# Four transformer layers on eight cores: the last attention job's maxima in four sets instead of two, GpSimd's products one by one, and an adapted plan

## The chip, the cores and the metric

The kernel runs on all 8 cores of one Trainium2 chip, with no traffic between them. The two batches of 512 tokens are split so that cores 0 to 3 each compute batch 0 and cores 4 to 7 batch 1. Every core computes the first two layers for all 512 tokens of its batch; from the last attention's query on it computes only its own 128 tokens. The time is the device time of the slowest core. Before the change it was 233.11 us, the median of 3 runs (232.76 to 242.53).

## What is computed

Four layers act on x (2 x 512 x 128), each modulated by a condition vector (shift, scale and gate from a small matrix).

- Layer 0: rms norm, attention with 16 heads of 8 (q and k normed and turned by positions), then silu(h w1) * (h w3) w2.
- Layer 1: layer norm, causal attention inside the 512 tokens, then a gelu mlp of 512.
- Layer 2: layer norm, attention of 16 query heads over 4 key heads (no mask), then a gelu mlp of 512.
- Layer 3: no attention; gelu(n w1) w2, then a gelu mlp of 256.

Each softmax is exact in the sense of the reference, which takes away the row maximum:

```
scores = einsum('bgrqk', q, k) * (1.0 / sqrt(HD))
a = softmax(scores)                 # exp(s - max s) / sum
x = x + g1 * (a v) @ wo.T
```

## The kernel before, in words

**Jobs.** An attention job is one tile of 128 queries of one layer. JOBS holds nine: four of layer 0, four of layer 1, and job 8, the core's own tile in layer 2. The work after an attention (output projection, norms, mlp, next projections) is done in chains (CHAINS); job 8 feeds chain 8, the tail of the kernel, in which nothing else is left to do.

**A job has two phases.** In the first, for each of the 16 heads, TensorE multiplies 128 queries with the keys into one of three smax banks (L1132) and VectorE takes the row maximum from it, negated (L929, into nmax). The heads are in two sets of eight. When a set is done (max_parts), VectorE splits its eight columns into a high and a low bf16 part (L941, L942, nmax_parts), TensorE turns them into rows (L1144), ScalarE copies them to SBUF (L731, max_rows) and SP sends them by DMA (L595) into rows 62 to 65 of the query operand qx. There the keys have ones, so the product of the second phase comes out with the maximum already taken away.

In the second phase a tick is one group of four heads and one key tile: TensorE writes transposed scores into one of two st banks (L1161 for layers 0 and 1, L1156 for layer 2), ScalarE takes the exponential (L714, probs), TensorE multiplies with the values into o_acc (L1181; pv). Job 8 has 16 ticks. The first tick of a group waits for the DMA of its set (max_loaded). When all are done ScalarE copies o_acc out (L722), TensorE transposes it (L1228, fold) and VectorE divides (L1063, L1064).

**Order.** Each stage has a point in a plan written out by hand (START_AT, CHAIN_AT, MAX_AT, TICK_AT, REP_AT, REP_START). make_plan sorts the stages by point, ties by rank, into one list ORDER, and each engine issues its share of the list in that order, waiting on semaphores. So a stage that waits holds back everything behind it on its engine. HEAT names stages after which TensorE multiplies constants into a free st bank (L1221), to no use for the result.

**Around the change.** HEAD_ORDER takes heads in the order 8, 0, 9, 1, 10, 2, 11, 3 (set 0: groups 0 and 2), then 12, 4, ... 15, 7 (set 1: groups 1 and 3). The ticks of job 8 alternate between the two groups of a set. The keys and queries of layer 0 are laid out by rep stages (L1301 on TensorE, L760 and L762 on ScalarE), before the first maximum.

**GpSimd** folds the gates into the weights once for each layer: gated(l) multiplies wout (L637), wdown (L640, two to four tiles) and one or two biases (L644). gated(0) waits for the first set of maxima (nmax_ready, 1); the other three only for their gates and weights, so that in GpSimd's order they follow gated(0) directly. GpSimd further takes x plus bias (L652), the power -1/2 of the norms (L661) and the causal mask of the probabilities (L690).

Of the kernel before, what the change touches and what calls it, by code (L numbers as in the profile page):

```python
# [128 lines left out]
]  # L129
TICK_BATCH = 2  # L130
FOLD_LAG = [6, 4, 2, 4, 5, 7, 4, 4, 4]
# [3 lines left out]
    2: [184, 185, 187, 187, 189, 190, 190, 193],  # L135
    3: [222, 223, 225, 229],
    4: [243, 251, 252, 266],
    5: [366],
    6: [382],
    7: [390, 392, 396],  # L140
# [15 lines left out]
   
# [57 lines left out]
def make_plan():  # L214
# [14 lines left out]
    for j, at in enumerate(MAX_AT):  # L229
        for i, h in enumerate(HEAD_ORDER):  # L230
            put(at[i], "max", j, h)
            if i % MAX_HEADS == MAX_HEADS - 1:
                put(at[i] + 2, "max_parts", j, i // MAX_HEADS)
                put(at[i] + 4, "max_rows", j, i // MAX_HEADS)
# [1173 lines left out]
```

## Time and profile before

| | |
|---|---|
| median of 3 runs | 233.11 us |
| the profiled execution: its own time | 232.26 us |
| its span on the slowest core (core 4) | 230.5 us |
| spans of the eight cores | 228.3 to 230.5 us |
| TensorE, VectorE, ScalarE, GpSimd busy on core 4 | 195.1, 148.3, 137.7, 47.3 us |

The span is from the first to the last instruction of a core. The profiled execution's own time is 1.8 us above its longest span. An engine's busy time says how much it did, not what the end waits for; for that the chain of waits and the order of time are read. A merged row of several instructions (x6) gives the time from the first's start to the last's end.

### The profile page before, as it was taken

Reading aid. Unit: us, or ns where it says so; the run is one execution under the profiler, and the core shown is the slowest. Engines: PE = TensorE matmul, PEld = TensorE weight load, DVE = VectorE, ACT = ScalarE, POOL = GpSimd, SP = SyncE. Lnnn points to the kernel's source line nnn. Section 1 sums busy time; section 2 is a strip of 40 time slices with the busy share of each in tenths; the row PEclk is TensorE's granted clock in tenths of the full one; section 3 lists DMA queues with packets and bytes.
Section 4 is the critical chain, followed back from the end, with each engine's and each line's share of the span. In section 5 each row is a group of like instructions: output and inputs, shape, how many; then the busy total and the mean of one; then the engine's idle time right before and its main releaser. Section 6 shows DMA issues by size and latency. Waiting matters only on the chain.

```text
span 230.5 us, 6118 instructions; the slowest of 8 cores (228.3 to 230.5 us)
## 1 busy us (share of the span) xinstructions
PE 195.1 (85%) x2386; PEld 132.0 (57%) x2388; DVE 148.3 (64%) x394; ACT 137.7 (60%) x286; POOL 47.3 (21%) x97
## 2 busy tenths in 40 slices
PE   0678998979998999798799899998977889897764
PEld 0578643545655666475586667665746665344643
DVE  4789759998997883554759796784446449801231
ACT  7474663875875757655354576779874561486242
POOL 6564003950001003000023022240331200000121
PEclk9995699997999999999769999999999999999999
DMA  3899421000000000000000000000000000000000
GB/s 66 107 383 292 143 63 37 5 1 3 4 4 1 4 4 5 0 0 3 1 4 1 4 0 6 4 4 0 4 3 0 0 3 0 1 5 3 0 1 11
DMA packets 7326, 6.78 MB, mean 29 GB/s; under 512 B 1837, under 2 KB 6274, under 8 KB 7298
## 3 DMA queue, kind: packets, MB, share of 16 engines
q1 hardware_dynamic: 7298, 6.40, 10.2%
q8 instruction: 19, 0.31, 0.6%
q14 instruction: 9, 0.07, 0.1%
HBM read 5.67 MB, written 0.07 MB: 25 GB/s over the span
## 4 chain that ended last, share of the span: by engine, by line
PE 58%; DVE 22%; ACT 8%; issue 5%; DMA 3%; POOL 1%; SPq 1%; DVEq 0%; ACTq 0%
PE o_acc L1181 11%; DVE nmax L929 10%; PE st L1161 7%; PE spare L1301 7%; PE smax L1132 7%; PE spare L1348 4%; PE st L1221 3%; PE spare L1312 3%; PE spare L1114 2%; PE spare L1228 2%; ACT probs L714 2%; PE spare L1248 2%; DMA qx<-max_rows 2%; DMA wada<-in_wada 2%; PE spare L1263 2%
## 5 line engine op out<-in xcount | busy, mean ns | idle before, releaser
L929 DVE TENSOR_REDUCE nmax<-smax 128x1 f32<-128x512 f32 (+3 forms) x144 | 78.1, 594 | 13.1 <-PE smax L1137 6.7
L714 ACT ACTIVATE probs<-st 128x512 f32<-128x512 f32 x120 | 65.0, 593 | 15.9 <-PE st L1161 11.0
L1132 PE MATMUL smax<-kx,qx 64*128 64x512 bf16 (+3 forms) x144 | 39.7, 360 | 4.3 <-DVE nmax L929 3.8
L1181 PE MATMUL o_acc<-probs,vx 128*9 128x128 f32 x960 | 38.6, 278 | 0.4 <-POOL probs L690 0.4
L1161 PE MATMUL st<-qx,kx 64*128 64x128 bf16 x416 | 32.0, 221 | 1.1 <-ACT probs L714 0.7
L661 POOL TENSOR_TENSOR rstd<-ve,minus_half 128x1 f32<-128x1 f32 (+1 forms) x17 | 10.4, 611 | 109.1 <-DVE ve L897 78.1
L1181 PEld LDWEIGHTS o_acc<-probs,vx 128*9 128x9 f32 x960 | 19.9, 90 | 9.7 <-issue 2.6
L1161 PEld LDWEIGHTS st<-qx,kx 64*128 64x128 bf16 x416 | 20.7, 95 | 7.8 <-ACT probs L714 4.4
L1132 PEld LDWEIGHTS smax<-kx,qx 64*128 64x128 bf16 x144 | 11.9, 94 | 20.8 <-DVE nmax L929 10.3
L760 ACT ACTIVATE kx<-spare,edge 128x512 bf16<-128x512 f32 (+1 forms) x19 | 12.6, 664 | 13.3 <-PE spare L1301 12.5
L1221 PE MATMUL st<-lay_k,ident 128*128 128x256 bf16 x126 | 19.2, 273 | 0.5 <-ACT probs L714 0.5
L1301 PE MATMUL spare<-parts,lay_k 128*128 128x128 bf16 (+2 forms) x112 | 15.9, 274 | 2.4 <-ACT parts L805 1.0
L908 DVE TENSOR_TENSOR x<-spare,x 128x128 f32<-128x128 f32 (+1 forms) x16 | 5.2, 322 | 19.7 <-PE spare L1348 14.1
L690 POOL TENSOR_SCALAR_AFFINE_SELECT probs<-probs 128x512 f32<-128x512 f32 x16 | 9.9, 640 | 37.8 <-ACT probs L714 37.8
L781 ACT ACTIVATE hT<-spare,mod_shift,mod_scale 128x128 f32<-128x128 f32 (+1 forms) x17 | 8.4, 496 | 11.9 <-PE spare L1248 10.3
L1137 PE MATMUL smax<-mask_h,ident_h 64*128 64x128 bf16 x128 | 14.3, 225 | 0.0
L1221 PEld LDWEIGHTS st<-lay_k,ident 128*128 128x128 bf16 x126 | 11.8, 99 | 3.4 <-issue 1.4
L1301 PEld LDWEIGHTS spare<-parts,lay_k 128*128 128x128 bf16 x114 | 8.4, 100 | 7.7 <-issue 1.7
L1248 PE MATMUL spare<-ident,xn 128*128 128x128 f32 x23 | 6.5, 329 | 5.6 <-DVE xn L987 5.1
L1137 PEld LDWEIGHTS smax<-mask_h,ident_h 64*128 64x128 bf16 x128 | 9.9, 98 | 1.9
L1348 PE MATMUL spare<-wdown,hidden 128*128 128x128 f32 (+1 forms) x68 | 9.9, 288 | 1.1 <-ACT hidden L830 0.8
L1063 DVE RECIPROCAL rden<-spare 128x16 f32<-128x16 f32 x9 | 2.3, 252 | 12.9 <-PE spare L1228 12.9
(139 smaller groups left out, 286.8 us busy)
## 6 DMA issues: line engine op xcount, KB each, us to landing
wada<-in_wada SPq DMA_DIRECT2D x3, 384.0 KB, 10.9
row<-in_row_vecs SPq DMA_DIRECT2D x1, 896.0 KB, 9.6
wqkv<-in_wqkv SPq DMA_DIRECT2D x3, 192.0 KB, 8.9
qx<-parts SPq DMA_DIRECT2D x12, 48.0 KB
wup<-in_wup SPq DMA_DIRECT2D x2, 256.0 KB, 6.2
wdown<-in_wdown SPq DMA_DIRECT2D x2, 256.0 KB, 7.6
wup<-in_wup SPq DMA_DIRECT2D x1, 341.0 KB
qx<-max_rows SPq DMA_DIRECT2D x18, 4.0 KB
```

The costliest lines, as they stand in the source:

```text
L661: pool.tensor_tensor(rstd[m % 2][:, 0:n], ve[m % 2][:, 0:n], minus_half[:, 0:n], ALU.pow).then_inc(rstd_ready, 1)
L714: nc.scalar.activation(probs[:, v % PROB_SLOTS, :], st[v % ST_BANKS][:, :], ACT.Exp, scale=SCALE).then_inc(exp_done, 1)
L760: last = nc.scalar.activation(into, here, ACT.Identity, bias=edge[:, :])
L929: nc.vector.tensor_reduce(nmax[:, n % NMAX_SLOTS, c:c + 1], smax[i % MAX_BANKS][:, 0:max_keys(j)], AX.X, ALU.max, negate=True).then_inc(sm ...
L1132: last = mm(smax[i % MAX_BANKS][:, 0:n], qx[l % 2][rows_, h % PLACES, q_slice(j)], kx[l % 2][rows_, k_place(l, h), 0:n], start=True, stop= ...
L1137: last = mm(smax[i % MAX_BANKS][:, n - 128:n], ident_h[rows_, plane, :], mask_h[rows_, plane, :], start=False, stop=i2 == 1)
L1161: last = mm(st[v % ST_BANKS][:, 128 * r:128 * r + 128], kx[l % 2][rows_, p, 128 * kt:128 * kt + 128], qx[l % 2][rows_, p, q_slice(j)], sta ...
L1181: last = mm(o_acc[VW * r:VW * r + HD + 1, 128 * g:128 * g + 128], vx[l % 2][:, H * kt + R * g + r, :], probs[:, v % PROB_SLOTS, 128 * r:12 ...
L1221: mm(st[v % ST_BANKS][:, 0:256], ident16[:, :], lay["k"][:, 0, 0:2, :].rearrange("k p m -> k (p m)"), start=True, stop=True)
L1248: last = nc.tensor.transpose(bank(*s)[:, 128 * t:128 * t + 128], xn[m % 2][:, t, :], ident[:, :])
L1301: last = mm(bank(*s)[:, n * a:n * a + n], lay[side][:, part, p if l < 2 or side == "q" else R * p, :], parts[m % 2][:, part, src:src + n], ...
L1348: last = mm(bank(*s)[:, D * t:D * t + D], hidden[m % 2][0:k, i, 128 * t:128 * t + 128], wdown[l][0:k, i, :], start=i == 0, stop=i == HID_T ...
```

## The change

It has four parts.

**1. Job 8's maxima go in four sets of four heads.** Set 0 is group 0 (heads 0 to 3), then groups 2, 1 and 3. Each set has its own split on VectorE, transpose, copy and DMA, of half the rows. In the list the order of stages is now: maxima 0, 1, (rep), 8, 9, 2, 3, 10, 11; both splits; maxima 4, 5; the transpose of set 0; v; the transpose of set 1; maxima 6, 7; split of set 2; maxima 12, 13; transpose of set 2; first two ticks; maxima 14, 15; split of set 3; two ticks; two pv; transpose of set 3; the rest of the ticks. Before, it was: eight maxima; split; v; 12, 4; transpose; 13, 14, 5, 6; two ticks; 15, 7; two ticks, two pv; split; transpose; the rest.

**2. Job 8's ticks go group by group**: 0, 2, 1, 3 with four key tiles each, instead of alternating between groups 0 and 2, then 1 and 3. Jobs 0 to 7 keep two sets and the alternation.

**3. gated(l) waits for nmax_ready, l + 2**: gated(0) for the second split of the run, gated(1) for the third, gated(2) for the fourth, gated(3) for the fifth. bias(0, 0, 0), the first bias addition, moves behind gated(2) in GpSimd's order.

**4. Plan numbers.** In the start, rep k2 moves behind k1, q1 behind the first two maxima, and k7 behind maximum 5. In layers 1 and 2 some stages change places with a neighbour: in jobs 5 and 6 a few maxima and rep stages, in chains 5 to 7 mid(5, 2), norm(6, 2, 0) and rep(5, 2). HEAT gets one more multiplication at hT(5, 2, 0), four at up(7, 1, 1) and two at max(8, 5). From the last pv of job 8 on the list is the same as before.

```diff
+ALONE = (len(JOBS) - 1,)
+def ticks_of(j, l, t):
+    for k in range(2):
+        kts = range(key_tiles(l, t))
+        for g, kt in [(g, kt) for g in (k, k + 2) for kt in kts] if j in ALONE else [(g, kt) for kt in kts for g in (k, k + 2)]:
+            yield j, g, kt
+SETS = [[(0,), (2,), (1,), (3,)] if j in ALONE else [(0, 2), (1, 3)] for j in range(len(JOBS))]
+def heads_of(groups):
+    return [R * g + r for r in range(R) for g in reversed(groups)]
...
-TICK_AT = [54, 90, 126, 162, 214, 237, 276, 305, 406]
+TICK_AT = [54, 90, 126, 162, 214, 237, 276, 305, 410]
...
-    [395, 395, 398, 398, 398, 398, 399, 399, 403, 403, 405, 405, 405, 405, 408, 408],
+    [395, 395, 398, 398, 398, 398, 399, 399, 401, 401, 405, 405, 408, 408, 411, 411],
...
+PARTS_LAG = [2, 2, 2, 2, 2, 2, 2, 2, 1]
+ROWS_LAG = [2, 3, 2, 2, 2, 2, 2, 2, 2]
...
-    ('k', 0): 30, ('q', 0): 32, ('k', 1): 35, ('k', 2): 23, ('k', 3): 42, ('k', 4): 26, ('q', 1): 35, ('k', 5): 43,
-    ('k', 6): 40, ('k', 7): 47,
+    ('k', 0): 30, ('q', 0): 32, ('k', 1): 35, ('k', 2): 37, ('k', 3): 42, ('k', 4): 26, ('q', 1): 39, ('k', 5): 43,
+    ('k', 6): 40, ('k', 7): 49,
...
-    (('zeros', 1), 8), (('gated', 0), 62), (('bias', 0, 0, 0), 62), (('bias', 1, 0, 0), 80), (('gated', 1), 62),
+    (('zeros', 1), 8), (('gated', 0), 62), (('bias', 0, 0, 0), 66), (('bias', 1, 0, 0), 80), (('gated', 1), 62),
...
                 pool.wait_ge(gates_ready, l // 2 + 1)
-                if l == 0:
-
-                    pool.wait_ge(nmax_ready, 1)
+
+                pool.wait_ge(nmax_ready, l + 2)
...
-                    sp.dma_start(qx[JOBS[j][0] % 2][MAX_ROW0:MAX_ROW0 + 2 * MAX_ROWS, R * k:R * k + R, q_slice(j)],
-                                 max_rows[:, n % 2, :]).then_inc(max_loaded[n % 2], 16)
+                    sp.dma_start(qx[JOBS[j][0] % 2][r0:r0 + MAX_ROWS * len(groups), p:p + R, q_slice(j)],
+                                 max_rows[0:MAX_ROWS * R * len(groups), n % 2, :]).then_inc(max_loaded[n % 2], 16)
...
                     if kt == 0:
-                        n = MAX_PARTS[(j, g % 2)]
+                        n = MAX_PARTS[(j, set_of(j, g))]
                         pe.wait_ge(max_loaded[n % 2], 16 * (n // 2 + 1))
```

## Rows read from the trace of the kernel before

**Rows 1.** The page: the chain of work that ended last, by engine and line.
```profile
PE 58%; DVE 22%; ACT 8%; issue 5%; DMA 3%; POOL 1%; SPq 1%; DVEq 0%; ACTq 0%
PE o_acc L1181 11%; DVE nmax L929 10%; PE st L1161 7%; PE spare L1301 7%; PE smax L1132 7%; PE spare L1348 4%; PE st L1221 3%; PE spare L1312 3%; PE spare L1114 2%; PE spare L1228 2%; ACT probs L714 2%; PE spare L1248 2%; DMA qx<-max_rows 2%; DMA wada<-in_wada 2%; PE spare L1263 2%
```

**Rows 2.** The cores view: span and mean granted TensorE clock of two cores.
```profile
core 4: 230.5 us, clock 0.956
...
core 6: 230.2 us, clock 0.956
```

**Rows 3.** Order of time, core 4, 41 to 74 us: start, length, engine, line, idle before.
```profile
42.12 0.17 DVE L942 TENSOR_TENSOR nmax_parts<-nmax,nmax_parts 128x8 bf16<-128x8 f32 x1
...
47.48 1.68 DVE L942 TENSOR_TENSOR nmax_parts<-nmax,nmax_parts 128x8 bf16<-128x8 f32 x1
...
48.28 0.86 POOL L644 TENSOR_TENSOR bias_g<-row,gates 128x128 f32<-128x128 f32 x2
...
49.22 0.22 PE L1144 MATMUL spare<-ident,nmax_parts 128*16 128x128 bf16 x1 [1.11 <-DVE nmax_parts L942]
...
73.82 0.70 POOL L661 TENSOR_TENSOR rstd<-ve,minus_half 128x2 f32<-128x2 f32 x1 [24.68 <-DVE ve L894]
```

**Rows 4.** Order of time: cores 0, 3, 6 (third split); cores 0, 3, 4 (job 0's o_sb).
```profile
46.54 1.71 DVE L942 TENSOR_TENSOR nmax_parts<-nmax,nmax_parts 128x8 bf16<-128x8 f32 x1
...
47.08 1.44 DVE L942 TENSOR_TENSOR nmax_parts<-nmax,nmax_parts 128x8 bf16<-128x8 f32 x1
...
47.46 1.47 DVE L942 TENSOR_TENSOR nmax_parts<-nmax,nmax_parts 128x8 bf16<-128x8 f32 x1
...
51.92 0.60 ACT L722 ACTIVATE o_sb<-o_acc 128x512 f32<-128x512 f32 x1 [0.83 <-PE o_acc L1181]
...
52.20 0.60 ACT L722 ACTIVATE o_sb<-o_acc 128x512 f32<-128x512 f32 x1 [0.84 <-PE o_acc L1181]
...
53.77 0.60 ACT L722 ACTIVATE o_sb<-o_acc 128x512 f32<-128x512 f32 x1 [1.77 <-PE o_acc L1181]
```

**Rows 5.** Stretches: PE, PEld, DVE, ACT, POOL busy, clock; core 4, last row core 6.
```profile
48.00:50.00 2.00, 0.89 (x26) 0.61 (x25) 2.00 (x3) 0.75 (x3) 1.14 (x3) 1.00 0.00 0
...
50.00:56.00 6.00, 5.94 (x85) 3.14 (x80) 4.59 (x10) 4.20 (x9) 0.00 (x0) 0.72 0.01 3
...
108.00:120.00 12.00, 10.31 (x78) 7.59 (x78) 7.76 (x31) 4.03 (x11) 2.21 (x4) 0.72 0.00 1
...
108.00:120.00 12.00, 10.91 (x81) 8.17 (x81) 6.85 (x26) 4.05 (x12) 1.77 (x3) 0.57 0.01 2
```

**Rows 6.** Order of time, core 4: job 8, the maxima and what runs between them.
```profile
189.92 0.61 PE L1221 MATMUL st<-lay_k,ident 128*128 128x256 bf16 x4
...
191.67 3.68 DVE L929 TENSOR_REDUCE nmax<-smax 128x1 f32<-128x512 f32 x6 [0.35 <-PE smax L1132]
...
195.66 4.87 DVE L929 TENSOR_REDUCE nmax<-smax 128x1 f32<-128x512 f32 x8
...
198.56 0.39 PE L1156 MATMUL st<-qx,kx 64*128 64x512 bf16 x2
```

**Rows 7.** Order of time, core 4: job 8, ScalarE from the first exponential on.
```profile
198.99 1.09 ACT L714 ACTIVATE probs<-st 128x512 f32<-128x512 f32 x2 [2.58 <-PE st L1156]
200.61 1.09 ACT L714 ACTIVATE probs<-st 128x512 f32<-128x512 f32 x2 [0.53 <-PE st L1156]
201.58 0.25 ACT L731 ACTIVATE max_rows<-spare 16x128 bf16<-16x128 bf16 x1
...
204.49 2.16 ACT L714 ACTIVATE probs<-st 128x512 f32<-128x512 f32 x4 [0.36 <-PE st L1156]
206.92 2.16 ACT L714 ACTIVATE probs<-st 128x512 f32<-128x512 f32 x4 [0.27 <-PE st L1156]
209.61 0.60 ACT L722 ACTIVATE o_sb<-o_acc 128x512 f32<-128x512 f32 x1 [0.53 <-PE o_acc L1181]
```

**Rows 8.** The chain of waits on core 4, 201 to 205 us: the second set's DMA.
```profile
201.85 2.17 DMA qx<-max_rows
```

More of the change, by code:

```diff
@@ L95, in key_tiles, with set_of @@
     return t + 1 if CAUSAL[l] else TT
-TICKS = [(j, g, kt) for j, (l, t) in enumerate(JOBS) for k in range(2) for kt in range(key_tiles(l, t)) for g in (k, k + 2)]
-HEAD_ORDER = [PLACES * e + R * k + r for k in range(2) for r in range(R) for e in (1, 0)]
+ALONE = (len(JOBS) - 1,)
[4 more added lines that the diff above has]
+            yield j, g, kt
+TICKS = [tick for j, (l, t) in enumerate(JOBS) for tick in ticks_of(j, l, t)]
+SETS = [[(0,), (2,), (1,), (3,)] if j in ALONE else [(0, 2), (1, 3)] for j in range(len(JOBS))]
+def heads_of(groups):
+    return [R * g + r for r in range(R) for g in reversed(groups)]
+def set_of(j, g):
+    return next(k for k, groups in enumerate(SETS[j]) if g in groups)
 TICK = {s: v for v, s in enumerate(TICKS)}
 CHAIN_AT = {
[5 rows of a table removed]
[5 rows of a table added]
     7: [346, 350, 353, 358, 358, 358, 359, 366, 367, 380, 386, 386, 401],
[1 row of a table removed]
[1 row of a table added]
 }
-TICK_AT = [54, 90, 126, 162, 214, 237, 276, 305, 406]
+TICK_AT = [54, 90, 126, 162, 214, 237, 276, 305, 410]
 MAX_AT = [
     [39, 39, 41, 41, 43, 43, 46, 46, 47, 47, 49, 49, 52, 52, 54, 54],
[1 row of a table removed]
[1 row of a table added]
     [94, 94, 98, 98, 99, 99, 106, 106, 110, 110, 114, 114, 116, 116, 126, 126],
[1 row of a table removed]
[1 row of a table added]
     [187, 188, 188, 188, 190, 190, 197, 197, 199, 200, 201, 202, 206, 206, 207, 207],
[2 rows of a table removed]
[2 rows of a table added]
     [259, 274, 279, 280, 282, 284, 286, 288, 295, 296, 298, 300, 300, 301, 310, 312],
[1 row of a table removed]
[1 row of a table added]
 ]
 TICK_BATCH = 2
-FOLD_LAG = [6, 4, 2, 4, 5, 7, 4, 4, 4]
+PARTS_LAG = [2, 2, 2, 2, 2, 2, 2, 2, 1]
+ROWS_LAG = [2, 3, 2, 2, 2, 2, 2, 2, 2]
+FOLD_LAG = [7, 4, 2, 3, 5, 5, 5, 3, 4]
 REP_AT = {
[L135 to L140, printed above, removed]
+    2: [184, 185, 186, 187, 189, 190, 190, 193],
+    3: [223, 224, 229, 231],
+    4: [242, 249, 251, 267],
+    5: [363],
+    6: [381],
+    7: [386, 388, 396],
 }
 LAY_AT = {
-    1: [25, 26, 27, 29],
+    1: [27, 33, 33, 43],
 }
@@ L173 @@
     (('gates', 1), 23), (('mods',), 15), (('build',), 14), (('exp_table',), 15), (('split', 0, 0), 16),
-    (('split', 1, 0), 16), (('mid', 0, 0), 18), (('mid', 1, 0), 18), (('evacuate',), 25), (('v', 0, 0), 53),
-    (('zeros', 1), 8), (('gated', 0), 62), (('bias', 0, 0, 0), 62), (('bias', 1, 0, 0), 80), (('gated', 1), 62),
+    (('split', 1, 0), 16), (('mid', 0, 0), 18), (('mid', 1, 0), 18), (('evacuate',), 34), (('v', 0, 0), 53),
+    (('zeros', 1), 8), (('gated', 0), 62), (('bias', 0, 0, 0), 66), (('bias', 1, 0, 0), 80), (('gated', 1), 62),
     (('gated', 2), 62), (('gated', 3), 88),
@@ L229, in make_plan @@
     for j, at in enumerate(MAX_AT):
[L230 to L234, printed above, removed]
+        points = iter(at)
+        for k, groups in enumerate(SETS[j]):
+            for h in heads_of(groups):
+                last = next(points)
+                put(last, "max", j, h)
+            put(last + PARTS_LAG[j], "max_parts", j, k)
+            put(last + PARTS_LAG[j] + ROWS_LAG[j], "max_rows", j, k)
     for j, at in enumerate(TICK_AT):
@@ L309, in check_maxima @@
     for before, (j, k) in zip(sets, sets[NMAX_SLOTS:]):
-        assert ORDER.index(("max_parts", *before)) < ORDER.index(("max", j, HEAD_ORDER[MAX_HEADS * k]))
+        assert ORDER.index(("max_parts", *before)) < ORDER.index(("max", j, heads_of(SETS[j][k])[0]))
 check_maxima()
@@ L726, in stage @@
                 elif s[0] == "max_rows":
-                    n, r = MAX_PARTS[s[1:]], MAX_ROWS * MAX_HEADS
+                    n, r = MAX_PARTS[s[1:]], MAX_ROWS * R * len(SETS[s[1]][s[2]])
                     wait_full(act, *s)
@@ L925, in stage @@
                     i = MAXES[s[1:]]
-                    c = R * (h // PLACES) + h % R
-                    n = MAX_PARTS[(j, h % PLACES // R)]
+                    k = set_of(j, h // R)
+                    c = R * SETS[j][k].index(h // R) + h % R
+                    n = MAX_PARTS[(j, k)]
                     dve.wait_ge(smax_full, i + 1)
@@ L933, in stage @@
                     n = MAX_PARTS[s[1:]]
-                    dve.wait_ge(smax_free, MAXES[(j, HEAD_ORDER[MAX_HEADS * k + MAX_HEADS - 1])] + 1)
+                    halves = len(SETS[j][k])
+                    dve.wait_ge(smax_free, MAXES[(j, heads_of(SETS[j][k])[-1])] + 1)
                     if n >= 2:
                         wait_full(dve, "max_rows", *list(MAX_PARTS)[n - 2])
-                    both = nmax_parts[:, n % 2, :].rearrange("p (e c r) -> p e c r", e=2, c=MAX_ROWS)
+                    both = nmax_parts[:, n % 2, 0:MAX_ROWS * R * halves].rearrange("p (e c r) -> p e c r", c=MAX_ROWS, r=R)
                     hi, lo = both[:, :, 0, :], both[:, :, 1, :]
-                    found = nmax[:, n % NMAX_SLOTS, :].rearrange("p (e r) -> p e r", e=2)
-                    alone = nmax[:, n % NMAX_SLOTS, :].rearrange("p (e r a) -> p e r a", e=2, a=1)
+                    found = nmax[:, n % NMAX_SLOTS, 0:R * halves].rearrange("p (e r) -> p e r", r=R)
+                    alone = nmax[:, n % NMAX_SLOTS, 0:R * halves].rearrange("p (e r a) -> p e r a", r=R, a=1)
                     link(nc.vector.tensor_reduce(hi, alone, AX.X, ALU.max))
```

7 lines of the change are left out of this document (4 added, 3 removed), and 24 rows, old and new, of tables (CHAIN_AT, HEAT, MAX_AT).

## The prediction

> **What bounds the kernel now.** I read the chain of waits first [rows 1]: 58% of it is TensorE and 22% VectorE, of which the row maxima (L929) alone are 10%; the DMA of the maxima is 2%. So for most of the span TensorE's work in its fixed order sets the end, and in two places, the start and job 8, VectorE does. The spans [rows 2] show where a gain has to arrive: cores 4 and 6 are 0.3 us apart, so what helps core 4 alone is worth 0.3 us. Then I read both places in order of time.
>
> At the start VectorE goes from maximum to maximum without a gap. Its third split takes 1.68 us (L942) where the second took 0.17 [rows 3], and it is over at 49.16, when GpSimd's row of products is (48.28 + 0.86 = 49.14). TensorE's transpose behind it had waited 1.11 us. Cores 0, 3 and 6 have the same, 1.71, 1.44 and 1.47 us [rows 4], and it goes one to one into what follows: core 0 copies job 0's o_sb 5.38 us after the split began (51.92 - 46.54), core 3 5.12 (52.20 - 47.08); 0.27 more wait, 0.26 later. Core 4 needs 6.29 (53.77 - 47.48), 0.94 more than core 0's pace for its wait (5.38 - 0.03 = 5.35). Its TensorE was busy for only 0.89 of the 2 us at 48 to 50, and in the 6 us behind them its granted clock was 0.72 of 2.4 GHz, that is part of them at 1.2 GHz [rows 5].
>
> In job 8 the maxima run at VectorE's pace, 0.61 us each (3.68 / 6), until the ticks begin [rows 6]: first scores at 198.56, first exponential 198.99, the last exponential's end 206.92 + 2.16 = 209.08, o_sb at 209.61 [rows 7]. From there on the list is unchanged, so the tail moves with it.
>
> **The change part by part.**
>
> *gated(l) one by one.* No work is added; products that followed each other are cut into four runs, each released just after a split. A run has five to seven products; at 0.43 us for one (half of 0.86) it takes 2 to 3 us. The next split is 5.4 us away (42.12 to 47.48 [rows 3]), so no run reaches it. The third split should cost 0.17, which gives 1.68 - 0.17 = 1.51 us (core 4) and 1.47 - 0.17 = 1.30 (core 6). Core 4 also gains the 0.94 us of the low clock, if TensorE has no hole there. The work in GpSimd's queue behind the later waits is bias(0, 0, 0) and the norms of chain 2, the first of which came at 73.82 after 24.68 us of idle GpSimd [rows 3]: that idle time hides the delay, and the cost is nothing. If the cover were gone, a norm would wait up to one run, 3 us, beside which job 1 goes on. Ends for the gain on core 6: 0 (the hole moves elsewhere) and 1.30 (nothing else can come of it). Does it last? From o_sb of job 0 to the end the chain is mostly TensorE's, which issues the same work; I let all of it through.
>
> The Trainium skill, "SBUF — State Buffer", section "SBUF: two separate sides", says that VectorE and GpSimd share a port pair by an exclusive lock, that a VectorE operation with two SBUF inputs needs it, and that whoever starts first holds it for its whole instruction. L942 has two SBUF inputs, so the rule names the right pair; but by its "whole instruction" the wait would end with one product, about 0.43 us (half of 0.86), and the change would be worth 0.3 us in the place of 1.3. The rows show a wait over all that was left of the run, so the sum goes by them.
>
> *Rep order at the start.* One rep less stands ahead of the first maximum (a rep keeps TensorE about as long as one maximum keeps VectorE, 0.6 to 0.8 us), but two then stand between the first pair and the second, and VectorE runs dry there. Nothing; ends -0.3 and +0.3.
>
> *Job 8, the maxima.* (a) The rep of q1 now stands behind one more heat of four; a heat of four took 0.61 as a record [rows 6], and its columns alone, 4 x 256 at 2.4 GHz, are 0.43. So VectorE's run of six begins at 192.10 in the place of 191.67. (b) Two splits follow each other. One costs VectorE 0.31 (191.67 + 3.68 = 195.35, next maximum 195.66); so +0.31. Six maxima, two splits: 192.10 + 3.68 + 0.62 = 196.40. (c) The transpose of set 2 stands ahead of the first tick and needs twelve maxima and the third split, where before eleven maxima were enough: 196.40 + 4 x 0.61 + 0.31 = 199.15. With the transpose (0.22 as a record) and some 0.2 for the heats of nine between maxima 6 and 12, the first scores come at 199.5 to 199.6, not 198.56: the first exponential at 200.0, +1.0. SP and ScalarE get two DMAs and two copies more; the copies take 0.25 each [rows 7], two of the four falling among the exponentials.
>
> *Job 8, the ticks.* Undisturbed, four exponentials take 206.92 - 204.49 = 2.43 us, so sixteen need 3 x 2.43 + 2.16 = 9.45; before they took 209.08 - 198.99 = 10.09. What was lost there was a hole of 0.53 behind the first pair, and 0.36 ahead of the ninth, when its first scores waited for the second set's DMA [rows 7, 8]. Now set 2's DMA starts near 199.8 and lands 2.17 later, at 202.0; it is needed at 200.0 + 2 x 2.43 = 204.9. Set 3: 199.15 + 4 x 0.61 + 0.31 = 201.9, landed at 204.6, needed at 207.3. Set 1 lands before 200. So the DMA wait goes: -0.64. But set 3's transpose stands in TensorE's queue behind the first two pv, which are over at about 201.5, and holds the fifth tick until 202.0; with one copy more in ScalarE's queue I add 0.4.
>
> Job 8 in sum: +1.0 - 0.64 + 0.4 = +0.8. Ends: -0.6 (heats hidden, first exponential not later, all holes gone) and +2.0 (start +1.5, the holes as before, the set 3 wait 0.5). Nearest are the rows of VectorE's own pace, which leave little freedom, hence +0.8.
>
> *The other plan moves.* In jobs 5 and 6 and chains 5 to 7 neighbours change places; the four more heats at up(7, 1, 1) and the rest fall into holes in which TensorE waits for ScalarE. Nothing; ends -0.8 and +0.5.
>
> **Sum.** Core 6: 230.2 - 1.3 + 0.8 = 229.7; core 4: 230.5 - 1.5 - 0.9 + 0.8 = 228.9. The slowest is then 229.7, 0.8 below 230.5, and the profiled execution's time 232.26 - 0.8 = 231.5. The median of the runs shown (233.11) is 0.85 above 232.26, the mean of the two lower runs 0.7 above; I take 0.7: **232.2**.
>
> **Rivals**, in the same terms (before: 233.0).
>
> *Job 8 costs more than the start gives.* TensorE's queue is in order, and the ticks now stand behind a split that needs twelve maxima. It decides from +1.3 us on in job 8. At the upper end, +2.0, the kernel gets slower: 233.0 - 1.3 + 2.0 = 233.7. For it: the first tick's place is certain, and ScalarE is idle for 2.58 us before it already [rows 7]. Against: it needs the old holes too. Chance 0.17.
>
> *Job 8 gains.* The holes close and the first exponential stays near 199, as the list keeps TensorE ahead of VectorE better than I see: -0.6, in all 233.0 - 1.3 - 0.6 = 231.1. Against: twelve maxima and three splits can't be over by 198.6 at VectorE's pace, unless chain 7 hands over earlier. Chance 0.20.
>
> *The clock takes it back.* Between 108 and 120 us both slow cores have a stretch at 1.2 GHz; core 4's granted clock was 0.72 over these 12 us, core 6's 0.57 [rows 5]. Work that comes 1.3 us earlier can meet it differently. If core 4 goes to 0.57 too, it loses at most 12 x 0.15 = 1.8: 228.9 + 1.8 = 230.7, about no change: 233.2. Chance 0.10; as much the other way lies within the forecast's case.
>
> *The stall doesn't go.* The split waits for something else, or, by the lock that the Trainium skill describes, only for one product; then core 6 keeps most of the 1.3 and job 8's 0.8 stands alone: 233.7. For it: the second split, beside the same products, took 0.17. Against: on all four cores the wait ends with the run. Chance 0.08.
>
> **How the numbers follow.** The forecast, a small gain, has 0.45, with its own range 231.4 to 233.0. With the bounds of job 8 and the plan moves, 230.7 to 234.0 leaves out about 2 in 10. About 2%, 4.7 us, is what a measurement of this kernel tells from no change; no case reaches it, as even both best ends (-1.5 - 0.6 - 0.8) make 2.9 us. Faster by over 2%: 0.02; within: 0.96; slower: 0.02.
>
> **What will show it.** L942 at 0.17 in the third split on every core, and GpSimd's products in four separate runs; o_sb of job 0 about 1.3 us earlier and core 4's clock at 50 to 56 us at 1.00; in job 8 the first exponential 1.0 us later counted from the first maximum, no DMA ahead of any tick in the chain, and 9.5 to 9.9 us from the first exponential to the last's end. I am wrong if another VectorE operation takes over the wait, if the first tick doesn't wait for the third split, or if a new stretch at 1.2 GHz appears.

## The result: 0.3% slower, and where the time went

The changed kernel takes 233.77 us (median of 20 runs, 232.63 to 234.52), the kernel before 232.93 in 20 runs on the same chips. The ratio is 1.0034, with a 95% interval of 1.0017 to 1.0050. That is 0.8 us slower (0.0034 x 233), where I forecast 0.8 us less. The time lies in the range given, but the sign was wrong.

The cores view of the kernel after shows it. The columns are the span and the mean granted TensorE clock:

```profile
core 0: 230.1 us, clock 0.954
...
core 5: 229.1 us, clock 0.968
...
core 7: 232.2 us, clock 0.941
```

The slowest core of before had 230.5 us at 0.956 [rows 2]. Core 7's mean clock is the first hint: it is lower than that of any core of before (0.941 against 0.956), so core 7 ran at 1.2 GHz for longer.

The page's chain of work that ended last, by engine and then by line:

```profile
PE 64%; DVE 14%; ACT 7%; issue 5%; DMA 5%; SPq 2%; POOL 1%; DVEq 0%; ACTq 0%
PE o_acc L1208 12%; PE smax L1159 8%; PE st L1188 8%; DVE nmax L955 7%; PE spare L1328 7%; DMA wada<-in_wada 5%; PE st L1248 4%; PE spare L1375 4%; PE spare L1339 3%; PE smax L1226 2%; ACT probs L739 2%; PE spare L1141 2%; PE spare L1255 2%
```

Against [rows 1] VectorE's share fell from 22% to 14% and TensorE's rose from 58% to 64%; the DMA of the maxima (qx, 2%) is no longer named. More of the chain now runs over TensorE and less over VectorE, and nothing was won by it.

**The start.** Order of time on core 0, VectorE (start, length, line; L955 is a maximum, L969 the second half of a split; in brackets the idle time before and what ended it):

```profile
32.52 4.88 DVE L955 TENSOR_REDUCE nmax<-smax 128x1 f32<-128x512 f32 x8 [0.46 <-PE smax L1159]
...
37.49 0.17 DVE L969 TENSOR_TENSOR nmax_parts<-nmax,nmax_parts 128x8 bf16<-128x8 f32 x1
...
41.50 1.29 DVE L955 TENSOR_REDUCE nmax<-smax 128x1 f32<-128x512 f32 x2 [1.45 <-PE smax L1159]
...
43.02 0.17 DVE L969 TENSOR_TENSOR nmax_parts<-nmax,nmax_parts 128x8 bf16<-128x8 f32 x1
...
48.21 0.17 DVE L969 TENSOR_TENSOR nmax_parts<-nmax,nmax_parts 128x8 bf16<-128x8 f32 x1
```

The third split takes 0.17 us, where [rows 3, 4] had 1.44 to 1.71. The stall is gone on all eight cores. But there is a hole of 1.45 us before the maximum at 41.50 that was not there before: first split to second is 5.53 us here (37.49 to 43.02) and 4.33 on core 4 of before (4.26 to 4.56 on its eight cores), from this row to the one at 42.12 in [rows 3]:

```profile
37.79 0.17 DVE L942 TENSOR_TENSOR nmax_parts<-nmax,nmax_parts 128x8 bf16<-128x8 f32 x1
```

The windows of cores 7 and 5 say why. After the seconds and the share come busy time and count of PE, PEld, DVE, ACT and POOL, then the granted clock:

```profile
core 7: us, PE busy (x) PEld busy (x) DVE busy (x) ACT busy (x) POOL busy (x), PEclk, DMA share, GB/s
36.00:38.00 2.00, 1.43 (x5) 0.41 (x5) 2.00 (x5) 0.00 (x0) 0.00 (x0) 0.88 0.18 49
38.00:40.00 2.00, 2.00 (x6) 0.34 (x4) 1.37 (x3) 0.68 (x2) 0.00 (x0) 0.50 0.00 0
...
42.00:44.00 2.00, 2.00 (x18) 1.36 (x18) 1.23 (x2) 1.68 (x3) 0.00 (x0) 0.50 0.00 0
```

```profile
36.00:38.00 2.00, 1.44 (x5) 0.49 (x6) 1.97 (x6) 0.00 (x0) 0.00 (x0) 1.00 0.18 49
38.00:40.00 2.00, 1.84 (x12) 0.97 (x10) 2.00 (x5) 0.83 (x2) 0.00 (x0) 1.00 0.01 4
```

Core 7 works at 0.50 (1.2 GHz) from 37.5 to 44.3 and the first 2 us of it show 6 multiplications, where core 5, at 2.4 GHz, shows 12. TensorE had been busy for 1.43 of the 2 us before. But core 5 had the same hole (1.44) and kept 2.4 GHz, so the hole alone doesn't decide it; an experiment below fills it. Seven of eight cores have such a stretch (3.4 us on five, 6.8 us on cores 1 and 7); core 5 has none, and no core of before has one here. The low stretch at 50 to 56 us that core 4 of before had [rows 5] is gone on every core.

GpSimd, core 0 (L662 and L669 are products of gated, first and last of a run), has one run behind each of the splits two to five; these are the first run and the start of the second:

```profile
43.32 0.46 POOL L662 TENSOR_TENSOR wout<-wout,gates 128x128 f32<-128x128 f32 x1 [23.69 <-DVE nmax_parts L969]
...
44.98 0.45 POOL L669 TENSOR_TENSOR bias_g<-row,gates 128x128 f32<-128x128 f32 x1
48.51 0.45 POOL L662 TENSOR_TENSOR wout<-wout,gates 128x128 f32<-128x128 f32 x1 [3.08 <-issue]
```

**Job 8.** Order of time on core 0, VectorE and TensorE among the maxima (L1248 are the heats, L1159 the scores for the maxima, L1171 a set's transpose, L1183 the scores of a tick):

```profile
187.69 0.39 PE L1159 MATMUL smax<-kx,qx 64*128 64x512 bf16 x1
188.00 0.61 PE L1248 MATMUL st<-lay_k,ident 128*128 128x256 bf16 x4
188.11 0.69 DVE L955 TENSOR_REDUCE nmax<-smax 128x1 f32<-128x512 f32 x1 [0.72 <-PE smax L1159]
188.55 0.39 PE L1159 MATMUL smax<-kx,qx 64*128 64x512 bf16 x1
...
190.61 3.68 DVE L955 TENSOR_REDUCE nmax<-smax 128x1 f32<-128x512 f32 x6 [0.95 <-PE smax L1159]
...
194.75 1.28 DVE L955 TENSOR_REDUCE nmax<-smax 128x1 f32<-128x512 f32 x2
...
196.20 0.69 DVE L955 TENSOR_REDUCE nmax<-smax 128x1 f32<-128x512 f32 x1 [0.17 <-PE smax L1159]
...
197.18 0.69 DVE L955 TENSOR_REDUCE nmax<-smax 128x1 f32<-128x512 f32 x1 [0.28 <-PE smax L1159]
...
198.31 0.22 PE L1171 MATMUL spare<-ident,nmax_parts 128*8 128x128 bf16 x1
198.46 0.39 PE L1183 MATMUL st<-qx,kx 64*128 64x512 bf16 x1
...
201.10 0.22 PE L1171 MATMUL spare<-ident,nmax_parts 128*8 128x128 bf16 x1
```

and ScalarE on the same core:

```profile
198.89 2.16 ACT L739 ACTIVATE probs<-st 128x512 f32<-128x512 f32 x4
...
201.67 2.17 ACT L739 ACTIVATE probs<-st 128x512 f32<-128x512 f32 x4
204.11 2.18 ACT L739 ACTIVATE probs<-st 128x512 f32<-128x512 f32 x4 [0.26 <-PE st L1183]
206.55 2.18 ACT L739 ACTIVATE probs<-st 128x512 f32<-128x512 f32 x4 [0.26 <-PE st L1183]
209.25 0.60 ACT L747 ACTIVATE o_sb<-o_acc 128x512 f32<-128x512 f32 x1 [0.53 <-PE o_acc L1208]
```

The exponentials take 9.84 us (198.89 to 206.55 + 2.18), where before they took 10.09 [rows 7]; both holes of before are gone, and the one left (201.05 to 201.67) lies behind set 3's transpose, at the fifth tick. But the first exponential stands 10.78 us behind the first maximum (188.11), where core 4 of before had 8.97 (198.99 in [rows 7], less this row's start):

```profile
190.02 1.29 DVE L929 TENSOR_REDUCE nmax<-smax 128x1 f32<-128x512 f32 x2 [0.72 <-PE smax L1132]
```

Each of the two distances, 10.78 and 8.97, is the same on all eight cores within 0.01 us. From one o_sb to the next, the path of job 8 (job 7's o_sb to job 8's) is 39.93 us on every core; before it was 38.39 to 38.58.

**The ledger.** Each stretch is cut at the first split (L969, in before L942) and at the copies of o_sb, so that it can be compared from kernel to kernel whatever the clock did before it. Low clock means 1.2 GHz:

| stretch, us | before | after |
|---|---|---|
| length of the third split | 1.43 to 1.73 | 0.17 |
| first split to o_sb of job 0 | 15.03 (15.98 and 16.08 with a low clock at 51) | 14.17 without a low clock (core 5), 14.6 to 14.8 with 3.4 us of it, 15.52 with 6.8 us |
| job 1 to job 2 / job 2 to job 3 | 15.76 / 25.27 | 16.68 / 24.10 |
| job 3 to job 4 | 17.17 to 18.93 | 17.08 to 19.10 |
| job 7 to job 8 | 38.39 to 38.58 | 39.93 |
| job 8 to the end | 20.90 | 20.90, cores 1 and 7 21.27 and 21.33 |

From before's core 4 to after's core 7, both the slowest, this is -0.46 at the start, -0.25 in layers 1 and 2, +1.54 in job 8 and +0.42 in the tail. The first maximum comes 0.32 us earlier, and from it to the first split takes 0.56 longer (6.17 us on every core of before, 6.72 on every core of after). With 0.13 in the other stretches the sum is +1.6, and 232.2 - 230.5 is 1.7.

### The profile page after: what moved, and what is told of

Read it like the earlier page. It is cut to its first block, busy times and chain, and to the rows that moved or that the text cites. A ratio compares the mean times of both kernels' runs of the same rounds, so it can differ in the third digit from the quotient of the medians.

```text
span 232.2 us, 6155 instructions; the slowest of 8 cores (228.5 to 232.2 us)
## 1 busy us (share of the span) xinstructions
PE 199.7 (86%) x2397; PEld 135.0 (58%) x2397; DVE 147.2 (63%) x398; ACT 137.9 (59%) x288; POOL 47.3 (20%) x97
## 4 chain that ended last, share of the span: by engine, by line
PE 64%; DVE 14%; ACT 7%; issue 5%; DMA 5%; SPq 2%; POOL 1%; DVEq 0%; ACTq 0%
PE o_acc L1208 12%; PE smax L1159 8%; PE st L1188 8%; DVE nmax L955 7%; PE spare L1328 7%; DMA wada<-in_wada 5%; PE st L1248 4%; PE spare L1375 4%; PE spare L1339 3%; PE smax L1226 2%; ACT probs L739 2%; PE spare L1141 2%; PE spare L1255 2%; PE spare L1275 1%; PE spare L1350 1%
## 5 line engine op out<-in xcount | busy, mean ns | idle before, releaser
L955 DVE TENSOR_REDUCE nmax<-smax 128x1 f32<-128x512 f32 (+3 forms) x144 | 78.3, 594 | 15.3 <-PE smax L1159 8.0
L1159 PE MATMUL smax<-kx,qx 64*128 64x512 bf16 (+3 forms) x144 | 40.9, 364 | 4.0 <-DVE nmax L955 3.1
L1208 PE MATMUL o_acc<-probs,vx 128*9 128x128 f32 x960 | 37.9, 274 | 0.4 <-POOL probs L715 0.4
L1159 PEld LDWEIGHTS smax<-kx,qx 64*128 64x128 bf16 x144 | 11.7, 95 | 20.8 <-issue 9.1
L1248 PE MATMUL st<-lay_k,ident 128*128 128x256 bf16 x133 | 20.7, 275 | 0.0
L1328 PE MATMUL spare<-parts,lay_k 128*128 128x128 bf16 (+2 forms) x114 | 16.6, 277 | 2.1 <-ACT parts L830 1.0
L1248 PEld LDWEIGHTS st<-lay_k,ident 128*128 128x128 bf16 x133 | 12.5, 100 | 3.2 <-issue 2.0
L756 ACT ACTIVATE max_rows<-spare 16x128 bf16<-16x128 bf16 (+1 forms) x20 | 5.2, 261 | 11.9 <-PE spare L1171 11.9
## 6 DMA issues: line engine op xcount, KB each, us to landing
row<-in_row_vecs SPq DMA_DIRECT2D x1, 896.0 KB, 10.2
```

Of the source, the lines that this page charges most:

```text
L955: nc.vector.tensor_reduce(nmax[:, n % NMAX_SLOTS, c:c + 1], smax[i % MAX_BANKS][:, 0:max_keys(j)], AX.X, ALU.max, negate=True).then_inc(sm ...
L1159: last = mm(smax[i % MAX_BANKS][:, 0:n], qx[l % 2][rows_, h % PLACES, q_slice(j)], kx[l % 2][rows_, k_place(l, h), 0:n], start=True, stop= ...
L1208: last = mm(o_acc[VW * r:VW * r + HD + 1, 128 * g:128 * g + 128], vx[l % 2][:, H * kt + R * g + r, :], probs[:, v % PROB_SLOTS, 128 * r:12 ...
L1248: mm(st[v % ST_BANKS][:, 0:256], ident16[:, :], lay["k"][:, 0, 0:2, :].rearrange("k p m -> k (p m)"), start=True, stop=True)
L1328: last = mm(bank(*s)[:, n * a:n * a + n], lay[side][:, part, p if l < 2 or side == "q" else R * p, :], parts[m % 2][:, part, src:src + n], ...
```

## The experiments

Each ratio is to the kernel before, run beside it, with its 95% interval. An interval of 0.2% either way is 0.5 us, so a difference between two of these kernels is known from the totals to about 0.7 us; where less is claimed, it is read from the stretches of the traces.

**One part at a time.** First the waits of GpSimd alone:

```diff
-                if l == 0:
-                    pool.wait_ge(nmax_ready, 1)
+                pool.wait_ge(nmax_ready, l + 2)
...
-    (('bias', 0, 0, 0), 62)
+    (('bias', 0, 0, 0), 66)
```

> The kernel before with the gated waits alone (gated(l) waits for nmax_ready, l + 2; the first bias addition behind gated(2)). Theory: the third split falls from 1.4 to 1.7 us to 0.17 on every core, job 0's o_sb comes 1.3 us earlier counted from the first split, no core has a low clock at 50 us, and the whole is 1.0 to 1.6 us faster than before (ratio 0.993 to 0.996). Rival (the stall is given back by the fixed order behind it): the split is short, but o_sb of job 0 comes under 0.5 us earlier and the time is that of before within 0.3 us.

Measured: 230.88 us, ratio 0.9939 (0.9918 to 0.9960), so -1.4 us. On core 6 (this kernel's lines stand one higher than before's, so L941 is the third split's second half):

```profile
46.48 0.17 DVE L941 TENSOR_TENSOR nmax_parts<-nmax,nmax_parts 128x8 bf16<-128x8 f32 x1
```

```profile
50.54 0.60 ACT L721 ACTIVATE o_sb<-o_acc 128x512 f32<-128x512 f32 x1 [0.59 <-PE o_acc L1180]
```

The split costs 0.17, and from the first split to o_sb of job 0 it is 13.67 to 13.90 us on all cores, 1.36 less than before. No core has a low clock at 50, and every later stretch lies within the spread of before. The stall and its price were read rightly.

Then the new order of the start alone, with GpSimd's old run in place. It moves more than the three reps: the transfers that lay out the queries (LAY_AT) and VectorE's evacuation of the gates (evacuate) come later too, and no run here separates these two:

```diff
-    ... ('k', 2): 23, ... ('q', 1): 35, ... ('k', 7): 47,
+    ... ('k', 2): 37, ... ('q', 1): 39, ... ('k', 7): 49,
-    1: [25, 26, 27, 29],
+    1: [27, 33, 33, 43],
-    (('evacuate',), 25)
+    (('evacuate',), 34)
```

> The kernel before with the new order of reps, of the lay transfers and of evacuate at the start alone. Theory: the reps q1 and k6 between the first and the second pair of maxima and k7 behind maximum 5 leave holes on TensorE at 34 to 38 us and put k7 between VectorE and its next maxima; most cores get 3 to 7 us at 1.2 GHz from 37 us on; the second split comes 0.5 to 1.5 us later than before, counted from the first, and the time is 0.5 to 1.5 us over before. Rival (the low clock at 38 us comes with the moved products of GpSimd or by chance): 8 cores show no low clock between 30 and 48 us and the time is that of before within 0.3 us.

Measured: 231.72 us, ratio 0.9977 (0.9960 to 0.9994), so not slower, as I had come to think, but if anything a little faster; what brings that isn't shown (in this trace no core has the low clock at 51 us that two cores of before had). The low clock at 37 us came all the same, on four cores (2, 4, 5 and 6). Its price is missing on three of them because the stall takes it up. The third split of cores 0, 4 and 6, in this order:

```profile
47.92 1.25 DVE L942 TENSOR_TENSOR nmax_parts<-nmax,nmax_parts 128x8 bf16<-128x8 f32 x1
...
48.05 0.65 DVE L942 TENSOR_TENSOR nmax_parts<-nmax,nmax_parts 128x8 bf16<-128x8 f32 x1
...
48.56 0.17 DVE L942 TENSOR_TENSOR nmax_parts<-nmax,nmax_parts 128x8 bf16<-128x8 f32 x1
```

Core 0 has no low clock (first split to second 4.74 us), core 4 has 3.4 us of it (5.52), core 6 6.8 us (6.37). The later the split comes, the shorter it waits: on cores 0 and 4 its end lies 11.36 and 11.38 us behind the first split, and on core 0 of before 11.34 (46.54 + 1.71 - 36.91). So GpSimd's run sets the end, and the order of the start is free as long as it is hidden by this wait. On core 6 the split came behind the run and the cover wasn't enough: first split to o_sb is 15.56 there, 15.03 to 15.05 on the other seven. Once the waits of GpSimd are changed too, it isn't.

Then the four sets and the tick order alone:

```diff
+ALONE = (len(JOBS) - 1,)
-TICK_AT = [..., 305, 406]
+TICK_AT = [..., 305, 410]
+PARTS_LAG = [2, 2, 2, 2, 2, 2, 2, 2, 1]
...
+    ('max', 8, 5): 2,
```

(with job 8's points, SETS and ticks_of as in the change)

> The kernel before with job 8's four sets, its tick order and its points alone. Theory: from job 7's o_sb to job 8's it takes 39.8 to 40.0 us instead of 38.4 to 38.6, the start is unchanged, and the time is 1.3 to 1.5 us over before (ratio 1.006). Rival (the longer job 8 comes only with the other moves in chains 5 to 7 and the heats): the same stretch takes 38.4 to 38.8 us and the time is that of before within 0.3 us.

Measured: 233.87 us, ratio 1.0070 (1.0052 to 1.0087), +1.6 us. Job 7 to job 8 is 39.93 on all cores, and the tail 21.13 to 21.79 instead of 20.90, on all cores, with 5 to 7 us of low clock that begin at 226 to 229 us.

And the change without its sets:

```diff
-ALONE = (len(JOBS) - 1,)
+ALONE = ()
```

(with job 8's old points, lag and heats)

> The kernel after with job 8 as before (two sets, alternating ticks, old points), the rest changed. Theory: job 8's 1.4 us come back, so it is 1.2 to 1.5 us faster than after and about 0.5 us faster than before. If instead the start order is all that made after slower, it is within 0.3 us of after.

Measured: 231.31 us, ratio 0.9963 (0.9944 to 0.9982). Its 0.9 us of gain are more than I expected. Against the waits alone (0.9939) it gives 0.6 us back, and against the whole change (1.0034) it is 1.6 us faster. So in steps: waits -1.4, plan moves +0.6, sets +1.6, in all +0.8. The waits and the sets are clear of the noise. The +0.6 is not, by the totals; that the start got longer is seen in the stretches, first split to o_sb of job 0 taking 14.17 to 14.76 us here and 13.67 to 13.90 with the waits alone.

**What makes job 8 long.** These four have GpSimd's new waits and the sets, with the old start and the old layers 1 and 2. In the first the heats behind maxima 0 and 1 are joined:

```diff
-    ('max', 8, 0): 4, ('max', 8, 1): 4,
+    ('max', 8, 0): 0, ('max', 8, 1): 8,
```

> The gated kernel of the first experiment with job 8's four sets, and the two heats of four behind maxima 0 and 1 put together as one heat of eight behind maximum 1: same work, one change of tile shape each way less on TensorE. In the kernel after, job 7's o_sb to job 8's took 39.93 us. Theory A (going from a maximum to a heat and back costs TensorE some 0.2 us besides the columns): 39.7 to 39.75. Theory B (only columns count): 39.9 to 39.95.

```profile
188.17 1.29 DVE L955 TENSOR_REDUCE nmax<-smax 128x1 f32<-128x512 f32 x2 [0.72 <-PE smax L1159]
190.46 3.68 DVE L955 TENSOR_REDUCE nmax<-smax 128x1 f32<-128x512 f32 x6 [1.00 <-PE smax L1159]
```

(core 0, VectorE.) The run of six begins 2.29 us behind the first maximum, not 2.50 (190.61 - 188.11), and job 7 to job 8 is 39.72. (One execution took 231.91 us.) The columns are the same, with one change from scores to heats and back less: this change costs 0.21 us beside the columns. In the kernel after, two scores with four heats between them stand 0.86 apart (the first was issued at 187.69, the second at 188.55): 0.43 are the columns of the heats (4 x 256 at 2.4 GHz; six heats in a row took 0.66 in this trace, 0.11 each), 0.21 those of a score (512), and the rest, 0.22, is this change. The Trainium skill, "TensorEngine Tiling (Array Packing)", section "Key Properties", says that a change of the tiling mode drains TensorE; scores use 64 rows of it and heats 128, and the 0.21 us agree with that, though no run here separates the drain from the rest of the issue.

In the second the heats behind the maxima of heads 0 to 7 are left out (multiplications of constants, which no result needs). They are 30, by the plan, and not the 31 named below:

```diff
-    ('max', 8, 1): 8, ('max', 8, 2): 4, ('max', 8, 3): 4, ('max', 8, 4): 3, ...
+    ('max', 8, 1): 0, ('max', 8, 2): 0, ('max', 8, 3): 0, ('max', 8, 4): 0, ...
```

> The same kernel (gated, four sets) without any heat behind job 8's maxima 0 to 7 (31 multiplications left out, of no use for the result). Theory A (with four sets the heats between the maxima, not VectorE, set the pace, as TensorE's maxima no longer come in pairs): 1.0 to 1.6 us less from o_sb 7 to o_sb 8, 38.4 to 38.9, if the clock stays at 2.4 GHz. Theory B (the third split and its transpose ahead of the first tick set it, at VectorE's pace): 39.4 to 39.8. If the clock falls to 1.2 GHz in or behind job 8, more than 40.5, or a longer tail than 20.9.

Measured: 238.69 us, ratio 1.0272 (1.0214 to 1.0331). On core 4 the first eight maxima now follow each other; behind them the windows of the same core, read as above:

```profile
188.19 5.10 DVE L955 TENSOR_REDUCE nmax<-smax 128x1 f32<-128x512 f32 x8 [0.72 <-PE smax L1159]
```

```profile
190.00:194.00 4.00, 2.66 (x7) 0.76 (x8) 3.93 (x11) 0.09 (x1) 0.00 (x0) 0.78 0.00 0
194.00:198.00 4.00, 3.26 (x12) 1.14 (x12) 2.73 (x7) 0.72 (x3) 0.00 (x0) 0.50 0.00 1
...
206.00:210.00 4.00, 4.00 (x38) 1.13 (x36) 0.00 (x0) 2.26 (x5) 0.00 (x0) 0.50 0.00 0
```

From 192.2 on core 4's TensorE is at 1.2 GHz for 27 us, and job 7 to job 8 takes 43.5 to 44.8 us. The heats save 3.7 to 5 us against the 39.72 of the kernel with them. VectorE's bare pace, from which I worked in the prediction, was not to be had by leaving them out.

In the third the first two ticks stand ahead of maxima 12 and 13, and in the fourth set 3's transpose stands behind ticks 5 and 6 as well:

```diff
-            put(at + 2 * TICK_BATCH * (i // TICK_BATCH), "st", v0 + i)
+            first = j in ALONE and i < TICK_BATCH
+            put(at - 3 * first + 2 * TICK_BATCH * (i // TICK_BATCH), "st", v0 + i)
```

> Gated, four sets, and the first two ticks of job 8 ahead of maxima 12 and 13 and of set 2's transpose. Theory B (the place of the first tick is what costs): first exponential 0.7 us earlier counted from the first maximum, and o_sb 7 to o_sb 8 39.1 to 39.4. Theory C (the fifth tick is held anyway by set 3's transpose, which waits for all sixteen maxima): first exponential earlier, but 39.8 to 39.95.

```diff
+    put(last + PARTS_LAG[j] + ROWS_LAG[j] + 4 * (j in ALONE and k == 3), "max_rows", j, k)
```

> As the kernel before it, and set 3's transpose four points later, behind ticks five and six. Theory C: now the gain shows, 39.0 to 39.4 from o_sb 7 to o_sb 8, unless set 3's DMA then lands behind the end of tick 12 (then 39.5 to 39.9 and a DMA wait in the chain).

The third has its first exponential 9.93 us behind the first maximum, 0.85 less, and still needs 40.06 from job 7 to job 8 on cores 1 to 4: what the start of the ticks gains, the fifth tick loses behind set 3's transpose. The other four cores need 43.5 to 44.1. On every core TensorE stands still for a microsecond before that transpose, and on cores 0, 5, 6 and 7 its clock is at 1.2 GHz from 201 to 203 us on, for 17 us. Core 0:

```profile
200.00 0.22 PE L1172 MATMUL spare<-ident,nmax_parts 128*8 128x128 bf16 x1 [1.02 <-DVE nmax_parts L970]
...
202.00:204.00 2.00, 2.00 (x20) 0.57 (x18) 0.00 (x0) 1.09 (x2) 0.00 (x0) 0.50 0.00 0
```

Its three executions took 236.35 to 238.38 us, some 5 us over the kernel before. The fourth, which closes this hole, has no low clock there on any core, and only with both moved does job 8 gain, 39.13 to 39.18. On core 0 of the fourth:

```profile
197.62 1.09 ACT L740 ACTIVATE probs<-st 128x512 f32<-128x512 f32 x2 [1.88 <-PE st L1184]
...
208.03 0.60 ACT L748 ACTIVATE o_sb<-o_acc 128x512 f32<-128x512 f32 x1 [0.53 <-PE o_acc L1209]
```

That is 0.8 us better than the change, and 0.74 worse than two sets. Its one execution took 232.31 us.

**What the start's order costs once it is bare.** All with GpSimd's new waits and the old job 8. With the new order and six heats in its hole:

```diff
+    ('max', 0, 3): 2, ('max', 0, 4): 4,
```

> Gated and the new start order, with six multiplications of no use to the result behind maxima 3 and 4 of job 0, where TensorE waits for VectorE. With gated and the new start order (the kernel after) seven of eight cores had 3 to 7 us at 1.2 GHz from 37 us on, and from the first split to job 0's o_sb took 14.6 to 14.8 us (3.4 us low) or 15.5 (6.8 us low), 14.17 without. Theory (the holes that the new order leaves on TensorE make the clock fall): no low clock between 30 and 48 us on any core and 14.2 to 14.3 everywhere. Rival (the fall has another cause, as the DMAs or the other cores): unchanged.

Measured: 230.51 us, ratio 0.9934 (0.9911 to 0.9956), not to be told from the waits alone (0.9939). No core has a low clock between 30 and 48 us; first split to second is 4.74 and first split to job 0's o_sb 14.16 on all eight cores. So filling the hole takes the low clock away; what made core 5 keep its clock without this stays open. Core 4, the window to hold against core 7's above:

```profile
38.00:40.00 2.00, 1.84 (x12) 1.19 (x11) 1.92 (x4) 0.84 (x3) 0.00 (x0) 1.00 0.01 4
```

With k7 alone put back, and no heats:

```diff
-    ('k', 6): 40, ('k', 7): 49,
+    ('k', 6): 40, ('k', 7): 47,
```

> Gated and the new start order, but rep k7 ahead of the first split again, as before. Theory A (k7 behind maximum 5 is what holds VectorE's next maxima): from the first split to the second 4.3 us and to o_sb 0 13.7 us, as gated alone, on cores without low clock. Theory B (q1 and k6 behind the first pair are enough): 4.7 and 14.1 us.

Measured: 232.02 us, ratio 0.9960 (0.9933 to 0.9987). On the six cores without a low clock at 38 us the two stretches are 4.26 to 4.54 and 13.68 to 13.97, as with the waits alone (4.25 to 4.48, 13.67 to 13.90), so k7 behind maximum 5 costs 0.48 us (4.74 less 4.26) and the rest of the order nothing behind the first split. But cores 0 and 4 have 6.8 us of low clock there and need 15.52.

The moves in layers 1 and 2 alone (the change's points of jobs 1 to 6 and chains 2 to 8, with their heats, and GpSimd's new waits), of which a part:

```diff
-FOLD_LAG = [6, 4, 2, 4, 5, 7, 4, 4, 4]
+ROWS_LAG = [2, 3, 2, 2, 2, 2, 2, 2, 2]
+FOLD_LAG = [7, 4, 2, 3, 5, 5, 5, 3, 4]
...
-    ... ('up', 7, 1, 1): 0,
+    ... ('up', 7, 1, 1): 4,
```

> Gated, and the plan moves of layers 1 and 2 (jobs 1 to 7, chains 2 to 7), start order and job 8 as before. Theory: from o_sb 1 to o_sb 2 0.92 us more, from 2 to 3 1.17 less, nothing else: 0.25 us faster than gated alone (ratio to before 0.992 to 0.994). Rival (the moves meet the low clock at 110 us otherwise and cost or bring more): over 0.5 us from gated alone either way.

Measured: 230.75 us, ratio 0.9932 (0.9906 to 0.9958), beside 0.9939 without them: the total can't tell them apart. The stretches can in part: job 1 to job 2 16.68, +0.92; job 2 to job 3 24.10, -1.17; together -0.25 on all cores. From job 3 to job 5 the low clock at 110 us differs from core to core and hides what the moves do; the last experiment below, without it, shows that they cost there what they gain here.

**A version that beats both.** All kernels so far lose 1.3 to 3.4 us between jobs 3 and 4 to a low clock at 107 to 119 us [rows 5]. With GpSimd's new waits, all else as before, and eleven heats there:

```diff
+    ('max', 4, 4): 2, ('max_rows', 4, 0): 2, ('out', 4, 0): 2, ('max', 4, 6): 5,
```

> Gated, old start and job 8, with eleven multiplications of no use to the result in jobs 3 and 4, at 105 to 109 us, where TensorE is idle for up to 1.2 us. Every core so far had 3.4 to 10.2 us at 1.2 GHz from 107 to 113 us on, and o_sb 3 to o_sb 4 took 17.0, 18.2 or 18.9 us with it. Theory (idle TensorE ahead of 110 us brings the fall): no low clock there, 16.0 to 16.5 us, and 1.5 us faster than gated alone. Rival (those six microseconds are weak anyway, in transposes and small products): low clock as before, 17 to 19 us, and no gain.

Measured: 229.18 us, ratio 0.9861 (0.9840 to 0.9882). Core 6, the window in which before had 0.57 [rows 5]:

```profile
108.00:120.00 12.00, 11.54 (x155) 8.57 (x155) 10.06 (x38) 5.50 (x15) 3.43 (x6) 1.00 0.01 2
```

Job 3 to job 4 is 15.68 to 15.69 on all eight cores, a little less than I expected. Two more put these heats into other kernels. The whole change with these and the six of the start, 17 in all:

```diff
+    ('max', 0, 3): 2, ('max', 0, 4): 4,
+    ('max', 4, 4): 2, ('max_rows', 4, 0): 2, ('out', 4, 0): 2, ('max', 4, 6): 5,
```

> The kernel after, whole, with the seventeen multiplications of no use to the result of the two experiments before: six in job 0, eleven in jobs 3 and 4. Theory (after is slower than before by job 8, 1.4 to 1.5 us, and by the new low clock at 38 us, which together outweigh the stall of the third split): both stretches of low clock go, from the first split to o_sb 0 it takes 14.2 us on every core, o_sb 3 to 4 15.7, job 7's o_sb to job 8's still 39.93. In all 2.0 to 3.0 us faster than after, and 1.2 to 1.5 us slower than the gated kernel with the eleven multiplications. Rival (the parts hang together otherwise): job 8's stretch changes by over 0.2 us, or the time is not between these bounds.

Measured: 229.50 us, ratio 0.9892 (0.9873 to 0.9911), with 39.93 still for job 8; against the version before it 0.7 us slower (0.0031 x 232), less than I expected of the sets; why it is less isn't shown. And the waits, the moves in layers 1 and 2, and the eleven heats:

```diff
+    ('max', 4, 4): 2, ('max_rows', 4, 0): 2, ('out', 4, 0): 2, ('max', 4, 6): 5,
```

> Gated, the moves of layers 1 and 2, and the eleven multiplications in jobs 3 and 4; start order and job 8 as before. Theory (the parts add): 0.25 us faster than the gated kernel with the eleven multiplications, 228.9 us or ratio 0.984 to 0.987 to before. Rival (with the moves the same multiplications miss the idle time): low clock at 110 us on some cores, o_sb 3 to 4 17 us or more there, and 0.5 to 1.5 us slower than that kernel.

Measured: 228.99 us, ratio 0.9849 (0.9823 to 0.9876), the fastest, though not to be told from 0.9861. Nor do the stretches show a gain: job 3 to job 4 is 15.84 (15.68 without the moves) and job 4 to job 5 15.91 (15.79), on every core, 0.28 us that use up the 0.25.

## Why the prediction was wrong

- *gated(l) one by one*: right. Predicted -1.3 (core 6) and -1.5 - 0.9 (core 4), measured -1.36 and the low clock gone, alone -1.4 us for the kernel. That the wait lasts for what is left of the run, and not for one product, is shown again by the three cores of the second experiment, whose wait got shorter by what the split came later.
- *Rep order at the start*: this step failed. I wrote nothing, ends -0.3 and +0.3. Up to the first split that is about right: VectorE runs dry there as I saw, 0.55 us from the first maximum to the first split (6.72 - 6.17), and the first maximum comes earlier (30.7 us against 31.2, the means of eight cores). Behind it the order costs 0.48 us by k7 behind maximum 5, and up to 1.36 more by TensorE's clock (15.52 - 14.16), which fell on seven of eight cores behind the new holes and on none when six heats filled them. I had costed the order only on VectorE and only ahead of the first split, and against a stretch that ended in a stall. The same edit removed the stall, so its cover was gone. I named what covers GpSimd's delay, and not that the stall covered this.
- *Job 8, the maxima*: a term mis-sized. In (a) I took 0.43 us for one more heat of four, their columns alone, where the row I quoted had 0.61; measured, the run of six begins 2.50 us behind the first maximum in the place of 1.65, +0.86. In (c) I took 0.2 for the heats between maxima 6 and 12. Measured, four maxima take 3.15 us (194.75 to 197.90) in the place of 2.44, +0.7, since TensorE, not VectorE, sets the pace: it has six heats, v and two transposes between maxima 5 and 6, five heats between 6 and 7 and four behind 7. Two splits took 0.46, not 0.62. In sum the first exponential came 1.8 us later, not 1.0.
- *Job 8, the ticks*: right in size, 9.84 us against 9.85 worked out (9.45 + 0.4). The chain of waits names no DMA ahead of a tick, and the fifth tick is held by set 3's transpose, as said.
- *The other plan moves*: nothing, as said, but not because they do nothing. They gain 0.25 us between jobs 1 and 3, where I named no move, and without the low clock at 110 us they lose 0.28 between jobs 3 and 5.
- *Beyond the list*: the tail, said to move with job 8 unchanged, is 0.4 us longer on the two slowest cores, from a low clock as the last layers begin. That the end of job 8 meets the clock at another moment fits this; what decides it is open, since kernels with two sets had it too (21.16 to 21.25 on four cores of the change without its sets, 21.66 on one core of the eleven-heat version).

Against 232.9 the terms are now -1.4 (waits), +0.6 (start order and other moves together, to about 0.7) and +1.6 (sets): +0.8. The sets' +1.6 and the waits' -1.4 alone already leave no gain. The nearest rival was the first: it decides from +1.3 in job 8, and +1.54 went beyond that, but by its terms this alone gives 233.2. The other 0.5 lie in the start and the tail. That its 233.7 is near the measured time is luck: it was worked out with +2.0 in job 8. The clock's rival had the right mechanism in the wrong place: it named 108 to 120 us, where before and after have the same spread, and the loss was at 37.

I didn't try a version of the four sets with the heats placed anew from nothing; whether it would reach two sets is open. The best found keeps 0.74 us of loss.
